# Linear attention: the end of a batch moved between the next batch's first channels, and values spread one channel ahead

### What does this kernel compute?

```python
xn = _layernorm(x)
# attention: 16 heads of 8 channels
q, k, v = heads of (xn @ qkv_w.T)
phi_q, phi_k = relu(q) + 1e-6, relu(k) + 1e-6
S = cumsum over positions of (phi_k[d] * v[e])
out[e] = sum over d of phi_q[d] * S[d, e]
s = (out / maximum(scale * pos, 1e-6)) @ proj_w.T
# feed-forward: 128 -> 512 -> 128
g = silu(gelu(xn @ w1 + b1) @ w2 + b2)
x = x + s * g
```

### What does the change do?

The end of a batch (the last three gathers, the division, the output projection, the addition into `x`) is taken out of the batch's own body and set between the first five channels of the next. Values are spread one channel ahead, channel 0 of the next batch at the end of channel 7. The second feed-forward product comes in channel 5, and the projections of the next batch in channels 6 and 7. The first feed-forward product's four parts are in channels 0 to 3. For this the PSUM banks are divided anew, `v_hi` and `v_lo` are doubled, `kv` goes from 3 to 4 buffers, and the loop is one first batch, three turns of two, and one last. A few set-up semaphores, here and in the mixture layer, are merged into others.

```diff
-        to_act, to_dve, qkv, summed = Ring(sem, "to_act", bank[0:1], F), Ring(sem, "to_dve", bank[1:5], HD + 2), \
-            Ring(sem, "qkv", bank[5:7], 4), Ring(sem, "summed", bank[7:8], 1)
+        to_act, products, spread_v, qkv, summed = Ring(sem, "to_act", bank[0:2], F), Ring(sem, "products", bank[2:3], 2), \
+            Ring(sem, "spread_v", bank[3:5], HD), Ring(sem, "qkv", bank[5:7], 4), Ring(sem, "summed", bank[7:8], 1)
...
+        def run(eng, first, body, end):
+
+            first()
+            body("first", 0, 0)
+            with eng.Fori(0, NB // 2 - 1, 1) as two:
+                body("middle", 2 * two + 1, 1)
+                body("middle", 2 * two + 2, 0)
+            body("last", NB - 1, 1)
+            end()
...
+            def body(kind, b, par):
+                if kind == "first":
+                    spread_values(b, par, 0)
+                for e in range(HD):
+                    if e < HD - 1:
+                        spread_values(b, par, e + 1)
+                    if e < F:
+                        bank, turn = to_act.job(b, par, e)
+                        pe.wait_ge(to_act.free, turn)
+                        split_product(bank[:, :], w1_hi[:, e * P:(e + 1) * P], w1_lo[:, e * P:(e + 1) * P]).then_inc(to_act.full, 1)
+                    if kind != "first" and e < LAG:
+                        add_up(b - 1, 1 - par, HD - LAG + e)
+                    if kind != "first" and e == 4:
+                        attend(b - 1, 1 - par)
+                    if e >= LAG:
+                        add_up(b, par, e - LAG)
+                    if kind != "last" and e == 4:
+                        turn_x(b + 1, 1 - par)
+                    if e == 5:
+                        bank, turn = products.job(b, par, Y)
+                        pe.wait_ge(products.free, turn)
+                        pe.wait_ge(to_act.free, to_act.drained(b, F - 1))
+                        for t in range(T):
+                            for f in range(F):
+                                last = pe.matmul(bank[:, t * P:(t + 1) * P], hT[:, f, t * P:(t + 1) * P], k.w2[:, f, :],
+                                                 start=(f == 0), stop=(f == F - 1))
+                        last.then_inc(products.full, 1)
+                    if kind != "last" and e >= 6:
+                        project(b + 1, 1 - par, ((K, 1), (V, 2)) if e == 6 else ((Q, 0),))
+                    if kind != "last" and e == 7:
+                        spread_values(b + 1, 1 - par, 0)
...
-                if more:
+                if kind != "last":
                     high(qkv, b + 1, 1 - par, X, x_hi)
-                act.wait_ge(to_dve.free, to_dve.drained(b, Y))
+                    high(qkv, b + 1, 1 - par, V, v_hi[1 - par])
+                act.wait_ge(products.free, products.drained(b, Y))
                 act.activation(g[:, :, :], y[:, :, :], ACT.Silu).then_inc(g_ready, 1)
-                if more:
-                    high(qkv, b + 1, 1 - par, V, v_hi)
...
-                    if more and e == 1:
+                    if more and e == 0:
                         ln.vector_stats(dve, b + 1, x_of(b + 1))
-                    if more and e == 4:
+                    if kind != "first" and e == 2:
+                        divide(b - 1, 1 - par)
+                    if more and e == 2:
                         ln.vector_scale(dve, b + 1, x_of(b + 1), xn)
...
+                    if kind != "first" and e == 4:
+                        add_in(b - 1, 1 - par)
+                    if more and e == 5:
+                        low(qkv, b + 1, 1 - par, X, 1, x_hi, x_lo)
+                    if e == 6:
+                        bank, turn = products.job(b, par, Y)
+                        dve.wait_ge(products.full, turn)
+                        dve.tensor_tensor(y[:, :, :], bank[:, :].rearrange("p (t o) -> p t o", o=D),
+                                          k.b2[:, :].unsqueeze(1).broadcast_to([P, T, D]), ALU.add).then_inc(products.free, 1)
+                    if more and e == 6:
+                        keys_and_values(b + 1, 1 - par)
+                    if more and e == 7:
+                        phi(b + 1, 1 - par, Q, phi_q)
```

More of the change, by code:

```diff
@@ L655, in layer1 @@
     F = 4
-    VE, Y, S = 0, HD, HD + 1
+    Y, S = 0, 1
     X, K, V, Q = range(4)
@@ L663, in layer1 @@
         xn = sb("xn", [P, T, D])
-        (x_hi, x_lo), (v_hi, v_lo) = halves("x", [P, N]), halves("v", [P, N])
+        x_hi, x_lo = halves("x", [P, N])
+        v_hi, v_lo = pair("v_hi", [P, N], F32R), pair("v_lo", [P, N], F32R)
         (qkv_hi, qkv_lo), (w1_hi, w1_lo) = halves("qkv", [P, 3, P]), halves("w1", [P, F * P])
         phi_q, phi_k = pair("phi_q", [P, N]), pair("phi_k", [P, N])
-        kv, sums, z = ([sb(f"{name}{i}", [P, N]) for i in range(n)] for name, n in (("kv", 3), ("sums", DEEP), ("z", DEEP)))
+        kv, sums, z = ([sb(f"{name}{i}", [P, N]) for i in range(n)] for name, n in (("kv", DEEP), ("sums", DEEP), ("z", DEEP)))
         oT, hT = sb("oT", [P, N]), sb("hT", [P, F, N])
@@ L677, in layer1 @@
         bank = banks(8)
-        to_act, to_dve, qkv, summed = Ring(sem, "to_act", bank[0:1], F), Ring(sem, "to_dve", bank[1:5], HD + 2), \
-            Ring(sem, "qkv", bank[5:7], 4), Ring(sem, "summed", bank[7:8], 1)
+        to_act, products, spread_v, qkv, summed = Ring(sem, "to_act", bank[0:2], F), Ring(sem, "products", bank[2:3], 2), \
+            Ring(sem, "spread_v", bank[3:5], HD), Ring(sem, "qkv", bank[5:7], 4), Ring(sem, "summed", bank[7:8], 1)
         scale_bank = bank[7]
-        per_head_done, spread_done, iota_done, abs_ready, exp_done, log_ready, scale_ready, scale_spread, scale_kept, split_ready, w_ready, \
+        per_head_done, spread_done, abs_ready, log_ready, scale_ready, scale_spread, scale_kept, split_ready, w_ready, \
             hi_ready, sums_ready, z_ready, g_ready, dve_setup, dve_own, summed_step = (sem(n) for n in (
-                "per_head_done", "spread_done", "iota_done", "abs_ready", "exp_done", "log_ready", "scale_ready",
+                "per_head_done", "spread_done", "abs_ready", "log_ready", "scale_ready",
                 "scale_spread", "scale_kept", "split_ready", "w_ready", "hi_ready", "sums_ready", "z_ready", "g_ready", "dve_setup", "dve_own",
@@ L705, in turn_x, with project @@
                 last.then_inc(qkv.full, 1)
-            def project(nb, npar):
+            def project(nb, npar, jobs=((K, 1), (V, 2), (Q, 0))):
                 pe.wait_ge(qkv.free, qkv.drained(nb, X))
-                for job, w in ((K, 1), (V, 2), (Q, 0)):
+                for job, w in jobs:
                     bank, turn = qkv.job(nb, npar, job)
@@ L722, in first @@
                 pe.wait_ge(w_ready, 1)
[L724 to L744, removed]
-                if more:
[L746 to L757, removed]
-                if more:
-                    project(b + 1, 1 - par)
-                bank, turn = to_dve.job(b, par, S)
@@ L761, in body, with add_up, attend @@
+            def add_up(b, par, e):
+                pe.wait_ge(z_ready, b * HD + (e + 1))
+                if e == 0:
+                    pe.wait_ge(summed.free, summed.job(b, par, 0)[1])
+                pe.matmul(summed.banks[0][:, :], gather[:, e, :], z[e % DEEP][:, :],
+                          start=(e == 0), stop=(e == HD - 1)).then_inc(summed_step, 1)
+            def attend(b, par):
+                bank, turn = products.job(b, par, S)
                 pe.wait_ge(summed.free, summed.drained(b, 0))
-                pe.wait_ge(to_dve.free, turn)
+                pe.wait_ge(products.free, turn)
@@ L765, in body, with spread_values @@
                                      start=True, stop=True)
-                last.then_inc(to_dve.full, 1)
-            pipelined(pe, first, body)
+                last.then_inc(products.full, 1)
+            def spread_values(b, par, e):
+                if e == 0:
+                    pe.wait_ge(qkv.free, qkv.drained(b, V))
+                bank, turn = spread_v.job(b, par, e)
+                pe.wait_ge(spread_v.free, turn)
+                pe.matmul(bank[:, :], spread_e[:, e, :], v_hi[par][:, :], start=True, stop=False)
+                pe.matmul(bank[:, :], spread_e[:, e, :], v_lo[par][:, :], start=False, stop=True).then_inc(spread_v.full, 1)
@@ L770, in _, with end @@
+            def end():
+                for e in range(HD - LAG, HD):
+                    add_up(NB - 1, 1, e)
+                attend(NB - 1, 1)
+            run(pe, first, body, end)
         @block.scalar
@@ L780, in first, with body @@
                 act.wait_ge(abs_ready, 1)
-                act.activation(ab_log[:, :], ab_abs[:, :], ACT.Exp, scale=-1.0).then_inc(exp_done, 1)
-                act.wait_ge(exp_done, 1)
+                act.activation(ab_log[:, :], ab_abs[:, :], ACT.Exp, scale=-1.0).then_inc(log_ready, 1)
+                act.wait_ge(log_ready, 1)
                 act.activation(ab_log[:, :], ab_log[:, :], ACT.Ln, bias=1.0).then_inc(log_ready, 1)
```

(99 more changed lines are left out.)

### What does the profiler show before the change?

The page is one execution under the profiler, slowest core; times in us unless marked ns, Lnnn a source line. Parts: engine busy times, 40 slices in busy tenths (PEclk is TensorE's granted clock), DMA queues, the critical chain, the costliest instruction groups (busy, mean ns, idle before and its releaser), DMA issues. The chain is left out here.

```text
span 2509.8 us, 42158 instructions
## 1 busy us (share of the span) xinstructions
PE 2187.9 (87%) x11340; PEld 1454.7 (58%) x11340; DVE 1896.6 (76%) x4319; ACT 1558.0 (62%) x3013; POOL 854.5 (34%) x748
## 2 busy tenths in 40 slices
PE   5889778777999989699989999999997588888878
PEld 3444445543333333388878877887886355656547
DVE  4778888877887788487788777768876677777756
ACT  2444322215777777578768867877886366666654
POOL 1222133340000000255565655546555233333331
PEclk8999998987999999899999999999998699999989
DMA  3000000000000000110010001000000000000001
GB/s 84 1 0 0 1 0 0 0 1 1 1 2 0 1 0 0 34 34 0 1 34 0 0 1 34 0 0 1 1 0 1 17 18 21 19 21 19 22 5 34
DMA packets 22491, 25.77 MB, mean 10 GB/s; under 512 B 4029, under 2 KB 12874, under 8 KB 22346
## 3 DMA queue, kind: packets, MB, share of 16 engines
q1 hardware_dynamic: 18314, 20.79, 3.1%
q10 hardware_dynamic: 4032, 3.38, 0.5%
HBM read 13.67 MB, written 2.10 MB: 6 GB/s over the span
## 5 line engine op out<-in xcount | busy, mean ns | idle before, releaser
L1442 ACT ACTIVATE a_probs<-a_bank 128x512 f32<-128x512 f32 (+3 forms) x1024 | 480.1, 521 | 178.2 <-PE a_bank L1257 84.4
L1963 ACT ACTIVATE moe_h<-moe_bank,moe_bias 128x512 f32<-128x512 f32 x512 | 344.7, 681 | 89.2 <-PE moe_bank L1871 88.8
L1639 DVE TENSOR_REDUCE a_maxima<-a_best_scores 128x2 f32<-128x1024 f32 x256 | 304.1, 1222 | 76.6 <-PE a_best_scores L1236 76.5
L2009 POOL TENSOR_TENSOR moe_h_lo<-moe_h,moe_h_hi 128x512 fp32r<-128x512 f32 x192 | 285.1, 1492 | 192.5 <-ACT moe_h_hi L1957 192.5
L2123 DVE TENSOR_TENSOR moe_h_lo<-moe_h,moe_h_hi 128x512 fp32r<-128x512 f32 x320 | 236.8, 757 | 144.4 <-ACT moe_h_hi L1957 144.4
L1957 ACT ACTIVATE moe_h_hi<-moe_h 128x512 fp32r<-128x512 f32 x512 | 307.4, 628 | 48.9 <-DVE moe_v L2173 48.9
L1635 DVE CUSTOM_DVE_ANT_0 a_best_scores<-a_best_scores,a_after_q 128x512 f32<-128x512 f32 (+3 forms) x512 | 240.0, 519 | 119.0 <-PE a_best_scores L1233 113.2
L1271 PE MATMUL a_bank<-a_probs,a_vaug 128*32 128x512 f32 (+3 forms) x2048 | 240.7, 543 | 9.7 <-ACT a_oT L1404 6.3
L128 POOL TENSOR_TENSOR all_ln_rstd<-all_ln_var,all_minus_half 128x4 f32<-128x4 f32 x74 | 75.8, 1025 | 458.9 <-DVE all_ln_var L117 454.5
L1869 PE MATMUL moe_bank<-moe_x_hi,moe_w_hi 128*128 128x512 f32 x512 | 212.4, 415 | 0.1
L1871 PE MATMUL moe_bank<-moe_x_hi,moe_w_lo 128*128 128x512 f32 x512 | 204.0, 399 | 0.0
(11 more groups left out here) (324 smaller groups left out, 4760.8 us busy)
## 6 DMA issues: line engine op xcount, KB each, us to landing
a_k_one<-a_k_st SPq DMA_DIRECT2D x128, 64.0 KB, 2.0
moe_w<-L_ffn_w SPq DMA_DIRECT2D x4, 1024.0 KB, 5.4
out<-all_x SPq DMA_DIRECT2D x8, 256.0 KB, 2.3
load_raw<-L_ffn_We SPq DMA_DIRECT2D x1, 512.0 KB
all_w<-L_ffn_w ACTq DMA_DIRECT2D x2, 256.0 KB
all_w_hidden<-L_attn_W_hidden ACTq DMA_DIRECT2D x1, 256.0 KB
load_raw<-L_attn_qkv_w SPq DMA_DIRECT2D x1, 192.0 KB
load_raw<-L_attn_W_qkv SPq DMA_DIRECT2D x1, 192.0 KB
```

Source lines behind the costliest of these rows:

```text
L1442: act.activation(probs[kt][:, h, weights(kt, rows(kt))], bank[:, rows(kt)], ACT.Exp, scale=SCALE)\
L1639: last = dve.tensor_reduce(maxima[ug % 2][:, qt, h0:h1 + 1, ROW_MAX], bank, AX_X, ALU.max)
L1963: act.activation(h[:, f, :], bank[:, :], ACT.Gelu, bias=bias[par][:, e * F + f:e * F + f + 1])\
L2009: pool.tensor_tensor(h_lo[e % 2][:, f, :], h[:, f, :], h_hi[e % 2][:, f, :].bitcast(F32), ALU.subtract)\
```

### What were the times without the change?

| what | value |
|---|---|
| time, median of 3 runs | 2513.91 us (2510.89 to 2514.34) |
| the profiled execution's own time | 2511.54 us |
| span of the profiled execution | 2509.8 us |
| granted TensorE clock, mean | 0.942 |
| busy over the whole span | PE 2187.9 us (87%), DVE 1896.6 us (76%), ACT 1558.0 us (62%), POOL 854.5 us (34%) |

### Did it help?

Run time went down by 1.5%.

The changed kernel takes 2473.99 us (median of 4 runs, 2472.45 to 2475.79); the kernel before, run beside it, 2512.4 us. The ratio is 0.985, with a 95% interval of 0.9834 to 0.9867: 38.4 us less. The time lies in the predicted range of 2458 to 2488 us, 4 us above the 2470 us that were forecast.

The account below looks back on a forecast made before the run. VectorE's batch period, TensorE close behind, was taken as the bound: 30.8 - 5.4 - 1.6 = 23.8 us, taken as 24.8. Seven periods give 42 us, the last tail about 2: 2514 - 44 = 2470 us, range 2458 to 2488.

Parts of the forecast that it names:

- The main cause: Linear attention layer's batch periods: end of a batch set between the next batch's channels, taking 5.4 us off each 30.8.
- the three waits: VectorE at a batch's end: 3.65 us for second feed-forward product, 1.03 for last gather product, 0.70 for values' rounded half.
- nothing would be left to end the waits late: At each batch's end, nothing would end VectorE's waits late, so all 5.4 us were taken off.
- a nearly full TensorE: In each batch period: TensorE, 25.3 busy us, close behind VectorE, so 24.8 us taken instead of 23.8.
- The second term: In each batch: 1.96 us scans wait for GpSimd's product; with four scaling operations, 1.6 us expected back.
- The sum over the layer: Linear attention layer: seven periods give 42 us, the last batch's tail about 2 us, 44 us in all.
- the last batch's tail: End of the layer's last batch: loses its feed-forward wait, about 2 us.
- The way to a slower time: Each channel: in-order TensorE's feed-forward product and old gathers delay the next; 1 us a batch gives 2521 us; slower chance 0.04.

### Why was the prediction right, and what it missed?

**The main cause, which was forecast: the end of a batch no longer stands alone.** In the kernel before, VectorE waited 5.25 us in each batch (21.0 us in four), 4.9 of them for the second feed-forward product, the last gather product and the rounded values, while nobody worked on a channel. In the changed kernel it waits 0.8 us, and a batch takes 24.65 us instead of 30.80. With the old end put back at the end of its own batch, and all else kept, a batch took 28.2 to 29.0 us and the kernel 2504.9 us, against 2474.0 us. Of the 43.4 us by which the layer ends earlier, 28.5 us, two thirds, were gone with it. The rest, some 2.1 us a batch, comes with the other parts of the change; no run divides it among them.

**Taking the three waits off whole (5.4 us, read from one batch) holds only where the whole chain moves.** With the feed-forward products moved early in the kernel before, and nothing else, its wait of 3.65 us went, but the wait for the last gather product grew from 1.03 to 3.14 us, and the kernel took 2505.5 us, 0.17% less than the kernel before. The waits lie over one chain: last scan, GpSimd's product, gathers, division. It has to be covered with other channels' work; shortening what stands beside it does little.

**That nothing would be left to end the waits late missed one new wait, and luck covered it.** VectorE waits 0.72 us in each batch for channel 7's values, behind the feed-forward product, whose single PSUM bank is still held by the old batch's product. With two banks for the products the period was 23.96 us. The prediction had allowed 1.0 us a batch (24.8 instead of 23.8 us), but for another reason, a nearly full TensorE. So the forecast period of 24.8 us met the measured 24.65 us by luck in this term: the allowance was put down to the wrong cause. With two banks, TensorE had the same work and ended nothing late.

**The second term was near.** The prediction read scans of 1.96 us, where others took 1.22, as waits for GpSimd's product, and expected 1.6 us a batch back from them and from the four scaling operations. The scans gave 1.3 us (49.9 to 44.6 us in four batches), the scaling operations 0.35 us (8.2 to 6.8 us), but the addition into `x` now runs beside GpSimd too and takes 1.15 instead of 0.69 us, net 1.2 us. The reading behind it holds. With GpSimd's product cut to a quarter of its columns, all scans took 1.21 us and the batch 22.59 us. The Trainium skill, page "SBUF — State Buffer", section "Who interferes with whom", says that a VectorE instruction with two SBUF inputs contends with a GpSimd instruction that reads SBUF, that one with at most one SBUF input, outside the 2-port modes, does not, and that the shared ports are an exclusive lock. By that rule the scans stretch and the product that reads PSUM does not; the trace agrees, with 1.94 us against 1.21 for the scans and 0.66 to 0.69 us for every product. A scan that started 0.42 us into GpSimd's product ended 1.08 us after that product did, which is nearly the whole of an unstretched scan.

**The sum over the layer was right, in other shares, and in part by luck.** Forecast were 7 x 6 us for the batch periods and 2 us less at the last batch's tail. Measured were 8.1 us for the first batch (31.26 to 23.17 us, as no old end falls into it), 36.4 us for the six middle ones, 2.4 us more for the last (25.81 to 28.22 us, as it carries two ends), and 1.25 us of an earlier start: 43.4 us in all, against 44 forecast. The tail moved against the forecast, and the first batch and the earlier start, which the forecast did not single out, made up for it.

**What the sum left out: the rest of the kernel.** It took the other layers as unchanged. The mixture layers took 906.9 us instead of 902.1, and that is most of the difference between 43.4 us in the layer and 38.4 us in the kernel. Two kernels with the mixture's old program took 902.1 and 904.5 us there, six with the new one 906.8 to 913.0 us, so the difference is more than the spread, but its size is not well known. In two places VectorE stands 6.6 us instead of 1.6 us with no visible releaser while the next layer's weights are loaded, and all the variants built on the changed kernel that kept the full load show 6.6 us there too. With the load cut to a quarter, the wait was 4.1 us, but the mixture layers took 907.2 us, no less than with the full load. So the cause of the 5 us is open. That VectorE's next instructions are fetched in that wait was only argued. The Trainium skill, page "Runtime: NRT & Kernel Launch", section "Instruction fetch mechanics", says that a taken branch out of the window at hand forces a DMA fetch before execution goes on. The trace shows one instruction packet between 1240 and 1245 us, inside the wait, which ends at 1245.1 us; no run here tells whose it is.

**The way to a slower time that the prediction named is real.** It said that TensorE, running in order with values only two banks ahead, would hold up each next channel behind the feed-forward product. With the end moved but the values spread in their own channel's turn, VectorE waited 3.21 us behind that product and 2.27 us behind the projections, a middle batch took 32.7 us in the mean, and the kernel 2537.0 us, 1% slower than the kernel before. Spreading one channel ahead is what kept the change from that.

### What carries over to other kernels?

When several engines pass a batch's end from one to the next, set that end between the next batch's first steps, and take the whole chain: with only one of its links moved, the wait reappears at the next link. On an engine that runs in order, put what the busiest engine asks for next in front of everything that may wait, and give a long product a bank of its own, so that it does not start behind another result's reader. Read the first and the last batch apart from the middle ones, and check the untouched layers too.

### What was not expected of the hardware?

- TensorE's granted clock was higher in the changed kernel: 0.93 to 1.00 in the middle batches, 0.89 to 0.94 before. In the kernel before, TensorE stood 2.10 us for GpSimd at the end of a batch, and the second feed-forward product behind it took 4.47 us (timeline of TensorE); in the changed kernel the same product took 3.83 us.

```profile
515.17 2.07 PE L729 MATMUL l_bank<-l_z,l_gather 128*128 128x512 f32 x2 [2.10 <-POOL l_z L816]
517.03 4.47 PE L753 MATMUL l_bank<-all_w,l_hT 128*128 128x128 f32 x32
```

The clock just there, kernel before (start:end, length, busy us and instructions of PE, PEld, DVE, ACT and POOL, granted clock, DMA share, GB/s), is near the lower of its two levels, 1.2 of 2.4 GHz:

```profile
515.00:517.00 2.00, 1.83 (x2) 0.84 (x3) 2.00 (x2) 0.00 (x0) 0.84 (x2) 0.54 0.00 0
517.00:519.00 2.00, 2.00 (x12) 1.96 (x11) 0.89 (x2) 0.00 (x0) 2.00 (x2) 0.61 0.00 0
519.00:521.00 2.00, 2.00 (x20) 2.00 (x19) 0.00 (x0) 0.00 (x0) 0.61 (x1) 1.00 0.00 0
```

Standing still for 2.1 us does not lower it each time. In the changed kernel TensorE also stood 2.10 us, up to 392.30 us, and the granted clock stayed at 1.00:

```profile
388.70:393.70 5.00, 2.90 (x10) 1.62 (x9) 5.00 (x8) 0.88 (x2) 2.54 (x2) 1.00 0.00 0
393.70:398.70 5.00, 3.70 (x19) 2.23 (x17) 4.92 (x6) 0.60 (x1) 1.87 (x2) 1.00 0.00 0
```

- After a change in one layer's program, another layer, whose batches still take 25.5 us each, took 5 us more at each of two places (35.0 to 39.9 us, and 35.0 to 40.1 us), and up to 1.6 us less in some batches beside them and at the third such place.
